# An LSTM over strided windows: the batch moved innermost in the state, and each layer cut along time instead of batch

## The chip, the cores and the metric

One core of a Trainium2 chip runs the whole kernel. The metric is the device time of one execution in microseconds (us). TensorE is called PE here, VectorE DVE, ScalarE ACT, GpSimd POOL; SP issues the loads and stores.

## The reference, cut to what matters

Four graph layers follow each other on x (16 batches, 512 nodes, 128 features), each with a residual and a layer norm. The change is in the second one. It makes two graph convolutions with a ReLU each and then, for p = 1 to 4 (the skip), runs an LSTM of its own weights over windows of p neighbouring nodes and writes the last state of each window back at the window's last node:

```python
h = relu(einsum('ts,bsh->bth', adj, x @ Wg0 + bg0))
h = relu(einsum('ts,bsh->bth', adj, h @ Wg1 + bg1))
for p in range(1, MAX_SKIP + 1):
    nw = Tv // p
    wins = h[:, :nw * p, :].reshape(Bv * nw, p, Hd)
    last = _lstm_last(Wih[p - 1], Whh[p - 1], bih[p - 1], bhh[p - 1], wins)
    idx = jnp.arange(nw) * p + (p - 1)
    h = h.at[:, idx, :].set(last.reshape(Bv, nw, Hd))
```

A step of the LSTM is g = x_t Wih + h Whh + bias, split into the gates i, f, g, o; then c = sigmoid(f) c + sigmoid(i) tanh(g) and h = sigmoid(o) tanh(c). The first step of a window has h = c = 0, so it needs neither Whh nor the gate f.

## The kernel before

The part that the change touches is the function dilated (line 622). It takes the 16 batches in four groups of four (GB = 4); the groups are a hardware loop of three rounds and a last one written out. Features lie on the 128 partitions, nodes along the free dimension. All products are made in three matmuls (products, line 94) from a high and a low half of each operand: high x high (L96), high x low (L97), low x high (L98).

**Steps.** LSTM (line 581) lists the 22 steps of a group, called k here: (p, s, q, w, gates), where s is the step inside the window, q the chunk and w the number of windows. With p = 1 a chunk is one batch of 512 windows (k = 0 to 3). For p = 2, 3, 4 there are two chunks of two batches each, and s runs outside q: k = 4 to 7, 8 to 13, 14 to 21, with 512, 340 and 256 columns a step.

**Tiles.** h_s (trace: d_h_split) holds the state of all nodes, as high and low half, `[P, 2, GB, N]`: batch outside, node inside. A step reads the columns s, s + p, s + 2p, ... of its batches (windows, line 602) as the moving operand; its last step (s = p - 1) writes back in the same pattern. In between, the state of a chunk lies gap-free in cell_s (d_cell_split). ps (d_banks) is eight PSUM banks: a ring of six for the gates and two for the convolutions.

**One step.** PE makes for each gate three matmuls with Wih on h_s and, from s = 1 on, three with Whh on cell_s; the Whh ones wait for the state of step k - 2, the same chunk (line 1014). ACT takes tanh of each gate (L880), DVE combines (L948, L954, L959), ACT takes the state's tanh (L886), and DVE makes h (L927) and splits it into the high half (L930) and the low half (L932). PE waits for the low half. DVE and ACT do the steps strictly one behind the other, so DVE's output of step k - 1 precedes its first instruction of step k.

**Units.** The two convolutions of a group are 16 units, numbered 0 to 15: four stages of four batches. A unit is 12 matmuls of 512 columns in stages 0 and 2, 16 of 128 columns in stage 1 and 4 of 512 in stage 3; ACT copies its bank to a high half, DVE makes the low half, and a unit waits for the low half of the unit two before. Units 12 to 15 (stage 3) of a group write h_s and are made at its start, mixed with steps 0 to 3. Units 0 to 11 of the next group, numbered 16 to 27, are spread over this one: UNITS_AT (line 658) puts eight of them at the even steps 6 to 20, in front of the Whh matmuls, and TAIL puts four at the end. The last group has none.

**End of a group.** PE turns h_s back (L1028: h_s is the stationary operand, the identity the moving one), 8 matmuls a batch. Batches 0 and 1 wait for step 20, batches 2 and 3 for step 21, since those are the two chunks. DVE adds the residual (L966), takes the norm's statistics, POOL the root, and DVE writes x (L147).

Of the kernel before, what the change touches and what calls it, by code (L numbers as in the profile page):

```python
# [20 lines left out]
F32R = mybir.dt.float32r  # L21
# [559 lines left out]
def lstm_steps():  # L581

    steps = [(1, 0, b, N, "igo") for b in range(GB)]
    for p in range(2, SKIPS + 1):
        steps += [(p, s, q, N // p, "igfo" if s else "igo") for s in range(p) for q in range(2)]
    return steps
# [12 lines left out]
def windows(tile, k):  # L602

    p, s, q, w, _ = LSTM[k]
    if p == 1:
        return tile[:, q]
    return tile[:, 2 * q:2 * q + 2, s:s + p * (w - 1) + 1:p]


def flat(tile, k):  # L610

    p, s, q, w, _ = LSTM[k]
    if p == 1:
        return tile
    return tile[:, 0:2 * w].rearrange("p (b w) -> p b w", b=2)


def columns(k):
    return LSTM[k][3] * (1 if LSTM[k][0] == 1 else 2)


def dilated(nc, d, x):
# [6 lines left out]
    with ExitStack() as ctx:  # L629
# [27 lines left out]
        assert GATES % RING == 0 and K == 22  # L657
        UNITS_AT = {6: 0, 8: 1, 10: 2, 12: 3, 14: 4, 16: 5, 18: 6, 20: 7}
        TAIL = ((8,), (9,), (10,), (11,))
# [38 lines left out]
        def unit_hi(act, g, n):  # L698

            stage, b = n // GB % 4, n % GB  # L700
            bank = ps[:, RING + n % 2]
            wait(act, conv_ready, g, n)
            if stage == 1:
                act.activation(h1_s[:, b, 0], bank.rearrange("p (c d) -> p c d", c=C), ACT.Relu
                               ).then_inc(conv_hi.sem, 1)
            elif stage == 3:
                act.activation(h_s[:, 0, b], bank, ACT.Relu).then_inc(conv_hi.sem, 1)
            else:
                act.copy(ax_s[:, b, 0], bank).then_inc(conv_hi.sem, 1)

        def unit_lo(dve, g, n):

            stage, b = n // GB % 4, n % GB
            bank = ps[:, RING + n % 2]
            wait(dve, conv_hi, g, n)
            if stage == 1:
                ins = dve.scalar_tensor_tensor(h1_s[:, b, 1], bank.rearrange("p (c d) -> p c d", c=C), 0.0,
                                               f(h1_s[:, b, 0]), ALU.max, ALU.subtract)
            elif stage == 3:
                ins = dve.scalar_tensor_tensor(h_s[:, 1, b], bank, 0.0, f(h_s[:, 0, b]), ALU.max, ALU.subtract)  # L720
            else:
                ins = dve.tensor_tensor(ax_s[:, b, 1], bank, f(ax_s[:, b, 0]), ALU.subtract)
            ins.then_inc(conv_lo.sem, 1)
# [116 lines left out]

        h_s = sb("d_h_split", [P, 2, GB, N], F32R)
        cell_s = sb("d_cell_split", [P, 2, 2, N], F32R)
# [28 lines left out]
        def _(act):  # L871
# [17 lines left out]
            def body(g, ahead):  # L889
                unit_hi(act, g, OUT_STAGE)  # L890
                for k in range(K):
                    if k < GB - 1:
                        unit_hi(act, g, OUT_STAGE + k + 1)
                    if k >= GB:
# [19 lines left out]
        def _(dve):  # L914
# [19 lines left out]
            def body(g, ahead):  # L934
                unit_lo(dve, g, OUT_STAGE)
                for k in range(K):
                    p, s, q, _, _ = LSTM[k]
                    w = columns(k)
                    gk = gates[:, k % 2]
                    if k < GB - 1:  # L940
                        unit_lo(dve, g, OUT_STAGE + k + 1)
                    if k >= GB:
# [39 lines left out]
        def _(pe):  # L982
            credit(pe, gate_ready, turned)

            def body(g, ahead):
                unit(pe, g, OUT_STAGE)
                for k in range(K):
                    p, s, q, _, names = LSTM[k]
                    if k < GB - 1:
                        unit(pe, g, OUT_STAGE + k + 1)  # L990
                    if s == 0 and ahead and k in UNITS_AT:
                        unit(pe, g, 4 * GB + UNITS_AT[k])

                    if p == 1:
                        wait(pe, conv_lo, g, OUT_STAGE + q)
                    elif s == 0:
                        wait(pe, h2_lo, g, 2 * q + 1 if p == 2 else k - 2)
                    for gate in names:
                        n = gate_number(k, gate)
                        cols = slice(GATE[gate] * D, (GATE[gate] + 1) * D)  # L1000
                        out = ps[:, n % RING, 0:columns(k)]
                        out = out if p == 1 else out.rearrange("p (b w) -> p b w", b=2)
                        if n < GB:
# [7 lines left out]
                    if s:  # L1011
# [3 lines left out]
                        for gate in names:  # L1015
# [5 lines left out]
                                     ).then_inc(gate_ready.sem, 1)  # L1021
                for b in range(GB):
                    if b % 2 == 0:
                        wait(pe, h2_lo, g, K - 2 + b // 2)
                    for c in range(C):
                        cols = slice(c * P, (c + 1) * P)
                        for h in range(2):
                            last = pe.matmul(ps[:, b, cols], h_s[:, h, b, cols], ident_r[:], start=h == 0, stop=h == 1)  # L1028
                    last.then_inc(turned.sem, 1)
                    if ahead:  # L1030
                        for u in TAIL[b]:
                            unit(pe, g, 4 * GB + u)
# [914 lines left out]
```

## Time and profile before

| | us |
|---|---|
| median of three runs | 1640.51 (1640.17 to 1640.64) |
| span of the profiled execution | 1639.4 |
| PE busy in it | 1477.5 (90%) |
| DVE busy | 896.3 (55%) |
| ACT busy | 576.9 (35%) |
| POOL busy | 282.2 (17%) |

The page's chain that ended last starts at about 1120 us, so it says nothing of the LSTM, whose first gate matmul starts at 437.4 us and whose last norm ends near 954 us. For that stretch the timelines of PE and DVE are the views to read: each row is an instruction, with its start, its duration, and in brackets the idle time of the engine ahead of it and what ended it. Matmuls overlap, so the time that one takes of PE is the distance to the next one's start.

### The profile page before, as it was taken

Reading aid. Unit: us, or ns where it says so; the run is one execution under the profiler, and the core shown is the slowest. Engines: PE = TensorE matmul, PEld = TensorE weight load, DVE = VectorE, ACT = ScalarE, POOL = GpSimd, SP = SyncE. Lnnn points to the kernel's source line nnn. Section 1 sums busy time; section 2 is a strip of 40 time slices with the busy share of each in tenths; the row PEclk is TensorE's granted clock in tenths of the full one; section 3 lists DMA queues with packets and bytes.
Section 4 is the critical chain, followed back from the end, with each engine's and each line's share of the span. In section 5 each row is a group of like instructions: output and inputs, shape, how many; then the busy total and the mean of one; then the engine's idle time right before and its main releaser. Section 6 shows DMA issues by size and latency. Waiting matters only on the chain. (4 is left out here: it accounts for less than half of the span.)

```text
span 1639.4 us, 25733 instructions
## 1 busy us (share of the span) xinstructions
PE 1477.5 (90%) x8096; PEld 1257.9 (77%) x8096; DVE 896.3 (55%) x2586; ACT 576.9 (35%) x1079; POOL 282.2 (17%) x333
## 2 busy tenths in 40 slices
PE   5899999995999899989999919674999999999997
PEld 4688988884768767957966818573799999999997
DVE  6623343434545655665574573594556556556553
ACT  2211202111444354344444404321444444444443
POOL 0054334213100200020010033152011111121001
PEclk9999999997899999999999959875899999999998
DMA  6010000002000000000000020001322222222210
GB/s 165 0 33 20 13 13 26 0 0 83 1 1 1 1 0 0 0 0 0 0 0 1 1 98 1 1 0 39 78 58 66 58 64 61 64 54 66 61 43 14
DMA packets 39354, 48.45 MB, mean 30 GB/s; under 512 B 5495, under 2 KB 23421, under 8 KB 39037
## 3 DMA queue, kind: packets, MB, share of 16 engines
q1 hardware_dynamic: 39292, 47.69, 11.6%
q8 instruction: 32, 0.52, 0.1%
q14 instruction: 30, 0.24, 0.0%
HBM read 18.31 MB, written 4.19 MB: 14 GB/s over the span
## 5 line engine op out<-in xcount | busy, mean ns | idle before, releaser
L1816 PEld LDWEIGHTS t_banks<-t_v,t_prob 128*128 128x128 f32 x2048 | 269.5, 192 | 22.0
L1702 DVE CUSTOM_DVE_ANT_0 t_masked<-t_banks,t_mask 128x512 f32<-128x512 f32 x256 | 176.2, 690 | 136.0 <-PE t_banks L1786 136.0
L1816 PE MATMUL t_banks<-t_v,t_prob 128*128 128x33 f32 x2048 | 250.5, 267 | 0.0
L1641 ACT ACTIVATE t_prob<-t_banks 128x512 f32<-128x512 f32 x256 | 153.1, 598 | 187.1 <-PE t_banks L1805 186.9
L880 ACT ACTIVATE d_gates<-d_banks,d_gate_bias 128x256 f32<-128x256 f32 (+2 forms) x312 | 163.1, 567 | 109.7 <-PE d_banks L98 106.1
L96 PE MATMUL d_banks<-d_h_split,d_wih_split 128*128 128x256 f32 (+2 forms) x312 | 149.5, 479 | 14.4 <-DVE d_h_split L720 10.6
L98 PE MATMUL d_banks<-d_h_split,d_wih_split 128*128 128x256 f32 (+2 forms) x312 | 148.9, 477 | 0.0
L97 PE MATMUL d_banks<-d_h_split,d_wih_split 128*128 128x256 f32 (+2 forms) x312 | 148.8, 477 | 0.0
L1803 PE MATMUL t_banks<-t_stack 98*128 98x512 f32 x256 | 117.3, 458 | 0.4 <-ACT t_stack L1668 0.4
L134 POOL TENSOR_SCALAR ln_var_eps<-ln_mean_var 128x4 f32<-128x4 f32 x48 | 13.0, 271 | 587.2 <-DVE ln_mean_var L126 587.2
L1786 PE MATMUL t_banks<-t_stack 96*128 96x512 f32 x256 | 103.3, 406 | 0.0
L1805 PE MATMUL t_banks<-t_mask_t,t_ident_r 128*128 128x512 f32 x256 | 101.7, 397 | 0.0
L96 PEld LDWEIGHTS d_banks<-d_h_split,d_wih_split 128*128 128x128 f32 x312 | 64.6, 207 | 46.5 <-issue 15.4
L147 DVE TENSOR_SCALAR x_all<-ln_sum,ln_mean_var,ln_rstd 128x128 f32 (+1 forms) x256 | 74.2, 354 | 33.9 <-POOL ln_rstd L139 33.4
L98 PEld LDWEIGHTS d_banks<-d_h_split,d_wih_split 128*128 128x128 f32 x312 | 65.8, 211 | 27.0 <-issue 13.6
L97 PEld LDWEIGHTS d_banks<-d_h_split,d_wih_split 128*128 128x128 f32 x312 | 64.7, 207 | 22.0 <-issue 10.8
L1627 POOL TENSOR_TENSOR ln_sum<-x_all,t_o_all 128x512 f32<-128x512 f32 x16 | 20.5, 1280 | 346.5 <-DVE t_o_all L1765 346.5
L504 ACT CAST base_split<-ps_base 128x512 fp32r<-128x512 f32 x32 | 18.8, 588 | 156.8 <-PE ps_base L98 156.8
L927 DVE SCALAR_TENSOR_TENSOR d_h<-d_gates,d_tc 128x512 f32<-128x512 f32 (+2 forms) x88 | 48.0, 545 | 44.8 <-ACT d_tc L886 44.8
L139 POOL TENSOR_TENSOR ln_rstd<-ln_var_eps,ln_power 128x4 f32<-128x4 f32 x64 | 67.7, 1058 | 11.8 <-POOL ln_var_eps L134 8.9
L98 PE MATMUL ps_z<-g_split,base_split 128*128 128x384 f32 x192 | 64.3, 335 | 0.0
L96 PE MATMUL ps_z<-g_split,base_split 128*128 128x384 f32 x192 | 64.3, 335 | 0.0
(347 smaller groups left out, 3302.9 us busy)
## 6 DMA issues: line engine op xcount, KB each, us to landing
t_stack<-t_qk SPq DMA_DIRECT2D x192, 128.0 KB, 2.4
x_all<-in_x SPq DMA_DIRECT2D x16, 256.0 KB, 5.4
xt<-in_xT SPq DMA_DIRECT2D x16, 256.0 KB, 2.6
out<-x_all SPq DMA_DIRECT2D x16, 256.0 KB, 2.3
s_adjt<-in_adjT SPq DMA_DIRECT2D x1, 1024.0 KB, 5.5
s_adj<-in_adj SPq DMA_DIRECT2D x1, 1024.0 KB, 7.8
d_at<-in_adjT SPq DMA_DIRECT2D x1, 1024.0 KB, 5.3
d_wih<-in_WihT SPq DMA_DIRECT2D x1, 1024.0 KB, 5.1
```

What stands on the lines that cost most here:

```text
L96: pe.matmul(out, lhs[0], rhs[0], start=start, stop=False)
L97: pe.matmul(out, lhs[0], rhs[1], start=False, stop=False)
L98: return pe.matmul(out, lhs[1], rhs[0], start=False, stop=stop)
L139: pool.tensor_tensor(self.rstd[:, k, :], self.var_eps[:, k, :], self.power[:], ALU.pow).then_inc(self.rooted.sem, 1)
L147: last = dve.tensor_scalar(out(c), self.sum[:, k, c, :], self.mean_var[:, k, c, 0:1], self.rstd[:, k, c:c + 1], ALU.subtract, ALU.mult)
L880: act.activation(gates[:, k % 2, GATE[gate], 0:columns(k)], ps[:, n % RING, 0:columns(k)], ACT.Tanh, bias=gate_b[:, p - 1, GATE[gate]:GATE ...
L1641: act.activation(prob[:, m % 4, c], ps[:, T + t % 2], ACT.Exp, scale=-1.0).then_inc(exp_done.sem, 1)
L1702: dve.tensor_tensor_reduce(masked[:, t % 2], ps[:, S + t % 2], mask[:, c], 1.0, -BIG, ALU.add, ALU.min, low[:, m % 4, c:c + 1]).then_inc(m ...
L1786: pe.matmul(ps[:, S + t % 2], stack[0:96, j, h, 0, c * P:(c + 1) * P], stack[0:96, j, h, 1], start=True, stop=True).then_inc(s_ready.sem, 1)
L1803: pe.matmul(ps[:, T + t % 2], stack[:, j, h, 1, c * P:(c + 1) * P], stack[:, j, h, 0], start=True, stop=False)
L1805: pe.matmul(ps[:, T + t % 2], ident_r[:], mask_t[:, c], start=False, stop=True).then_inc(t_ready.sem, 1)
L1816: last = pe.matmul(ps[:, O + m % 2, q * (DH + 1):(q + 1) * (DH + 1)], prob[:, m % 4, c, q * P:(q + 1) * P], v_w[:, j, c, h], start=c == 0, ...
```

## The change

Three things change together.

1. h_s becomes `[P, 2, N, GB]`: node outside, batch inside. A window's element is now four adjacent values, the four batches.
2. A chunk is a run of nodes over all four batches: a quarter of the nodes for p = 1, a half for the others. The numbers of columns stay 512, 512, 340 and 256, and so do the numbers of steps, gates and matmuls.
3. What depends on the cut is moved. Step 0 needs all four batches, so units 12 to 15 are made in a row ahead of it, and unit 16 (unit 0 of the next group) moves from step 6 to step 0, behind them. At the end no batch is whole before step 21: after step 20 the first halves of batches 0 and 1 are turned and unit 24 is made, the rest follows after step 21.

```diff
-    steps = [(1, 0, b, N, "igo") for b in range(GB)]
+    steps = [(1, 0, q, N // GB, "igo") for q in range(GB)]
     for p in range(2, SKIPS + 1):
-        steps += [(p, s, q, N // p, "igfo" if s else "igo") for s in range(p) for q in range(2)]
+        steps += [(p, s, q, N // p // 2, "igfo" if s else "igo") for s in range(p) for q in range(2)]
...
-    if p == 1:
-        return tile[:, q]
-    return tile[:, 2 * q:2 * q + 2, s:s + p * (w - 1) + 1:p]
+    first = q * p * w + s
+    return tile[:, first:first + p * (w - 1) + 1:p]
...
-    return tile[:, 0:2 * w].rearrange("p (b w) -> p b w", b=2)
+    return tile[:, 0:columns(k)].rearrange("p (w b) -> p w b", b=GB)
...
-        UNITS_AT = {6: 0, 8: 1, 10: 2, 12: 3, 14: 4, 16: 5, 18: 6, 20: 7}
+        UNITS_AT = {0: 0, 8: 1, 10: 2, 12: 3, 14: 4, 16: 5, 18: 6, 20: 7}
...
-                act.activation(h_s[:, 0, b], bank, ACT.Relu).then_inc(conv_hi.sem, 1)
+                act.activation(h_s[:, 0, :, b], bank, ACT.Relu).then_inc(conv_hi.sem, 1)
...
-                ins = dve.scalar_tensor_tensor(h_s[:, 1, b], bank, 0.0, f(h_s[:, 0, b]), ALU.max, ALU.subtract)
+                ins = dve.scalar_tensor_tensor(h_s[:, 1, :, b], bank, 0.0, f(h_s[:, 0, :, b]), ALU.max, ALU.subtract)
...
-        h_s = sb("d_h_split", [P, 2, GB, N], F32R)
+        h_s = sb("d_h_split", [P, 2, N, GB], F32R)
...
-                unit(pe, g, OUT_STAGE)
+                for b in range(GB):
+                    unit(pe, g, OUT_STAGE + b)
                 for k in range(K):
                     p, s, q, _, names = LSTM[k]
-                    if k < GB - 1:
-                        unit(pe, g, OUT_STAGE + k + 1)
                     if s == 0 and ahead and k in UNITS_AT:
                         unit(pe, g, 4 * GB + UNITS_AT[k])
 
-                    if p == 1:
-                        wait(pe, conv_lo, g, OUT_STAGE + q)
-                    elif s == 0:
+                    if k == 0:
+                        wait(pe, conv_lo, g, OUT_STAGE + GB - 1)
+                    elif p > 1 and s == 0:
                         wait(pe, h2_lo, g, 2 * q + 1 if p == 2 else k - 2)
...
+                wait(pe, h2_lo, g, K - 2)
+                for b in range(2):
+                    turn(b, 0)
+                if ahead:
+                    for u in TAIL[0]:
+                        unit(pe, g, 4 * GB + u)
+                wait(pe, h2_lo, g, K - 1)
+                for b in range(GB):
+                    if b >= 2:
+                        turn(b, 0)
+                    turn(b, 1).then_inc(turned.sem, 1)
+                    if ahead and b:
                         for u in TAIL[b]:
                             unit(pe, g, 4 * GB + u)
```

turn(b, half) is two of a batch's four turning blocks, four matmuls, now with `h_s[:, h, cols, b]` as the stationary operand. ACT's and DVE's parts of the units move with PE's.

The start of the last group on ACT, before: the rectified copies of units 12 to 15 (L707) stand between the gates' tanh (L880). The other name in brackets is the semaphore waited for.

```order
L707 ACTIVATE d_h_split<-d_banks 128x512 [waits d_conv_ready] x2
L880 ACTIVATE d_gates<-d_banks,d_gate_bias 128x512 [waits d_gate_ready,d_h2_done]
L880 ACTIVATE d_gates<-d_banks,d_gate_bias 128x512 [waits d_gate_ready] x2
L707 ACTIVATE d_h_split<-d_banks 128x512 [waits d_conv_ready]
L880 ACTIVATE d_gates<-d_banks,d_gate_bias 128x512 [waits d_gate_ready,d_h2_done]
```

And after, where these lines are L703 and L876:

```order
L703 ACTIVATE d_h_split<-d_banks 128x512 [waits d_conv_ready] x4
L876 ACTIVATE d_gates<-d_banks,d_gate_bias 128x512 [waits d_gate_ready,d_h2_done]
L876 ACTIVATE d_gates<-d_banks,d_gate_bias 128x512 [waits d_gate_ready] x2
L876 ACTIVATE d_gates<-d_banks,d_gate_bias 128x512 [waits d_gate_ready,d_h2_done]
L876 ACTIVATE d_gates<-d_banks,d_gate_bias 128x512 [waits d_gate_ready]
```

All four copies are now ahead of the first gate; in the groups before the last, unit 16's copy stands behind them too.

The end of the last group on PE, before: the last products of step 21, then the turns.

```order
L96 MATMUL d_banks<-d_cell_split,d_whh_split 128x256
L97 MATMUL d_banks<-d_cell_split,d_whh_split 128x256
L98 MATMUL d_banks<-d_cell_split,d_whh_split 128x256
L1028 MATMUL d_banks<-d_ident_r,d_h_split 128x128 [waits d_h2_lo]
L1028 MATMUL d_banks<-d_ident_r,d_h_split 128x128 x15
L1028 MATMUL d_banks<-d_ident_r,d_h_split 128x128 [waits d_h2_lo]
L1028 MATMUL d_banks<-d_ident_r,d_h_split 128x128 x15
```

And after:

```order
L96 MATMUL d_banks<-d_cell_split,d_whh_split 128x256
L97 MATMUL d_banks<-d_cell_split,d_whh_split 128x256
L98 MATMUL d_banks<-d_cell_split,d_whh_split 128x256
L1018 MATMUL d_banks<-d_ident_r,d_h_split 128x128 [waits d_h2_lo]
L1018 MATMUL d_banks<-d_ident_r,d_h_split 128x128 x7
L1018 MATMUL d_banks<-d_ident_r,d_h_split 128x128 [waits d_h2_lo]
L1018 MATMUL d_banks<-d_ident_r,d_h_split 128x128 x23
```

Of 32 turning matmuls 16 stood ahead of the wait for step 21, now 8 do, and no batch is complete among them.

## Rows read from the trace of the kernel before

**Rows 1.** The page's first line.

```profile
span 1639.4 us, 25733 instructions
```

**Rows 2.** PE timeline, first group: start, duration, engine, line, operation, operands.

```profile
468.80 0.62 PE L96 MATMUL d_banks<-d_h_split,d_wih_split 128*128 128x512 f32 x1
...
474.21 0.43 PE L96 MATMUL d_banks<-d_cell_split,d_whh_split 128*128 128x512 f32 x1
...
477.00 0.39 PE L96 MATMUL d_banks<-d_at_split,d_x_split 128*128 128x512 f32 x1
...
479.80 0.46 PE L96 MATMUL d_banks<-d_h_split,d_wih_split 128*128 128x340 f32 x1
...
493.64 0.46 PE L96 MATMUL d_banks<-d_h_split,d_wih_split 128*128 128x340 f32 x1
...
497.25 0.34 PE L96 MATMUL d_banks<-d_cell_split,d_whh_split 128*128 128x340 f32 x1
...
499.15 0.46 PE L96 MATMUL d_banks<-d_h_split,d_wih_split 128*128 128x340 f32 x1
...
524.90 0.39 PE L96 MATMUL d_banks<-d_h_split,d_wih_split 128*128 128x256 f32 x1
...
527.66 0.30 PE L96 MATMUL d_banks<-d_cell_split,d_whh_split 128*128 128x256 f32 x1
...
529.10 0.39 PE L96 MATMUL d_banks<-d_h_split,d_wih_split 128*128 128x256 f32 x1
```

**Rows 3.** Groups by shape over the LSTM: count, busy us, mean ns, idle before.

```profile
L97 PE MATMUL d_banks<-d_h_split,d_wih_split 128*128 128x512 f32 x104 | 56.6, 544 | 0.0
```

**Rows 4.** DVE timeline: steps 2 and 3, then skips 3 and 4 of the last group.

```profile
449.23 0.69 DVE L948 SCALAR_TENSOR_TENSOR d_state<-d_gates 128x512 f32<-128x512 f32 x1 [0.23 <-ACT d_gates L880]
449.84 0.68 DVE L927 SCALAR_TENSOR_TENSOR d_h<-d_gates,d_tc 128x512 f32<-128x512 f32 x1
...
451.63 0.68 DVE L927 SCALAR_TENSOR_TENSOR d_h<-d_gates,d_tc 128x512 f32<-128x512 f32 x1
...
894.59 0.51 DVE L948 SCALAR_TENSOR_TENSOR d_ig<-d_gates 128x340 f32<-128x340 f32 x1 [1.89 <-ACT d_gates L880]
...
897.70 0.51 DVE L932 TENSOR_TENSOR d_cell_split<-d_h,d_cell_split 128x340 fp32r<-128x340 f32 x1
...
928.54 0.43 DVE L948 SCALAR_TENSOR_TENSOR d_ig<-d_gates 128x256 f32<-128x256 f32 x1 [1.11 <-ACT d_gates L880]
...
929.43 0.43 DVE L959 SCALAR_TENSOR_TENSOR d_state<-d_fc,d_ig 128x256 f32<-128x256 f32 x1
...
931.20 0.43 DVE L932 TENSOR_TENSOR d_cell_split<-d_h,d_cell_split 128x256 fp32r<-128x256 f32 x1
```

**Rows 5.** Timelines, last group: unit 12's split, steps 4 and 8, last split.

```profile
838.08 1.28 DVE L720 SCALAR_TENSOR_TENSOR d_h_split<-d_banks,d_h_split 128x512 fp32r<-128x512 f32 x2
...
851.31 0.70 PE L96 MATMUL d_banks<-d_h_split,d_wih_split 128*128 128x512 f32 x1
...
876.33 0.46 PE L96 MATMUL d_banks<-d_h_split,d_wih_split 128*128 128x340 f32 x1
...
939.70 0.61 DVE L932 TENSOR_TENSOR d_h_split<-d_h,d_h_split 128x256 fp32r<-128x256 f32 x1
```

**Rows 6.** Timelines from first group to second, then busy times and clock by stretch.

```profile
436.57 0.69 DVE L720 SCALAR_TENSOR_TENSOR d_h_split<-d_banks,d_h_split 128x512 fp32r<-128x512 f32 x1 [2.72 <-ACT d_h_split L707]
...
549.47 1.00 PE L1028 MATMUL d_banks<-d_ident_r,d_h_split 128*128 128x128 f32 x8
...
552.19 0.63 DVE L932 TENSOR_TENSOR d_h_split<-d_h,d_h_split 128x256 fp32r<-128x256 f32 x1
...
570.00 1.28 DVE L720 SCALAR_TENSOR_TENSOR d_h_split<-d_banks,d_h_split 128x512 fp32r<-128x512 f32 x2
...
570.81 0.79 PE L96 MATMUL d_banks<-d_h_split,d_wih_split 128*128 128x512 f32 x1 [3.28 <-DVE d_h_split L720]
...
571.00:577.00 6.00, 6.00 (x15) 4.67 (x16) 1.83 (x2) 2.32 (x4) 4.13 (x5) 0.54 0.00 0
```

The columns of the last row are the stretch and its length, then PE, PEld, DVE, ACT and POOL busy (with counts), the granted clock, and the DMAs' share and rate.

More of the change, by code:

```diff
@@ L604, in windows @@
     p, s, q, w, _ = LSTM[k]
-    if p == 1:
-        return tile[:, q]
-    return tile[:, 2 * q:2 * q + 2, s:s + p * (w - 1) + 1:p]
+    first = q * p * w + s
+    return tile[:, first:first + p * (w - 1) + 1:p]
 def flat(tile, k):
-    p, s, q, w, _ = LSTM[k]
-    if p == 1:
-        return tile
-    return tile[:, 0:2 * w].rearrange("p (b w) -> p b w", b=2)
+    return tile[:, 0:columns(k)].rearrange("p (w b) -> p w b", b=GB)
 def columns(k):
-    return LSTM[k][3] * (1 if LSTM[k][0] == 1 else 2)
+    return LSTM[k][3] * GB
 def dilated(nc, d, x):
@@ L889, in body @@
             def body(g, ahead):
-                unit_hi(act, g, OUT_STAGE)
+                for b in range(GB):
+                    unit_hi(act, g, OUT_STAGE + b)
                 for k in range(K):
-                    if k < GB - 1:
-                        unit_hi(act, g, OUT_STAGE + k + 1)
                     if k >= GB:
@@ L934, in body @@
             def body(g, ahead):
-                unit_lo(dve, g, OUT_STAGE)
+                for b in range(GB):
+                    unit_lo(dve, g, OUT_STAGE + b)
                 for k in range(K):
@@ L939, in body @@
                     gk = gates[:, k % 2]
-                    if k < GB - 1:
-                        unit_lo(dve, g, OUT_STAGE + k + 1)
                     if k >= GB:
@@ L985, in body @@
             def body(g, ahead):
-                unit(pe, g, OUT_STAGE)
+                for b in range(GB):
+                    unit(pe, g, OUT_STAGE + b)
                 for k in range(K):
                     p, s, q, _, names = LSTM[k]
-                    if k < GB - 1:
-                        unit(pe, g, OUT_STAGE + k + 1)
                     if s == 0 and ahead and k in UNITS_AT:
                         unit(pe, g, 4 * GB + UNITS_AT[k])
-                    if p == 1:
-                        wait(pe, conv_lo, g, OUT_STAGE + q)
-                    elif s == 0:
+                    if k == 0:
+                        wait(pe, conv_lo, g, OUT_STAGE + GB - 1)
+                    elif p > 1 and s == 0:
                         wait(pe, h2_lo, g, 2 * q + 1 if p == 2 else k - 2)
@@ L1000, in body @@
                         cols = slice(GATE[gate] * D, (GATE[gate] + 1) * D)
-                        out = ps[:, n % RING, 0:columns(k)]
-                        out = out if p == 1 else out.rearrange("p (b w) -> p b w", b=2)
+                        out = flat(ps[:, n % RING], k)
                         if n < GB:
@@ L1021, in body, with turn @@
                                      ).then_inc(gate_ready.sem, 1)
[L1022 to L1025, printed above, removed]
+                def turn(b, half):
+                    for c in (2 * half, 2 * half + 1):
                         cols = slice(c * P, (c + 1) * P)
                         for h in range(2):
-                            last = pe.matmul(ps[:, b, cols], h_s[:, h, b, cols], ident_r[:], start=h == 0, stop=h == 1)
-                    last.then_inc(turned.sem, 1)
-                    if ahead:
+                            last = pe.matmul(ps[:, b, cols], h_s[:, h, cols, b], ident_r[:], start=h == 0, stop=h == 1)
+                    return last
+                wait(pe, h2_lo, g, K - 2)
[5 more added lines that the diff above has]
+                wait(pe, h2_lo, g, K - 1)
+                for b in range(GB):
+                    if b >= 2:
+                        turn(b, 0)
+                    turn(b, 1).then_inc(turned.sem, 1)
+                    if ahead and b:
                         for u in TAIL[b]:
```

## The prediction

> **What bounds the kernel now.** I read the page's first line for the span, the PE timeline of the LSTM stretch, and then the DVE timeline beside it for what would be late next. The profiled execution spans 1639.4 us [rows 1]. The diff touches only the LSTM part, which runs from about 437 us to 954 us: four groups of four batches, 22 steps each. In it PE is almost never idle; its longest wait in the first three groups, 3.3 us, is at a group's start, for DVE's split of the last convolution [rows 6]. So there a shorter PE instruction shortens the time until another engine's chain is late.
>
> Look in the PE timeline at the distance from one matmul's start to the next, not at the duration printed [rows 2]. Twelve matmuls on d_h_split with 512 columns (skip 2) take 474.21 - 468.80 = 5.41 us, 0.451 each; the next twelve, of the same size on d_cell_split, take 477.00 - 474.21 = 2.79 us, 0.2325 each. With 340 columns (skip 3) it is 3.61/12 = 0.301 against 1.90/12 = 0.158, with 256 (skip 4) 2.76/12 = 0.230 against 1.44/12 = 0.120. Per column that is 0.88 to 0.90 ns against 0.45 to 0.47 ns. The two kinds differ in one thing: d_cell_split is read element after element, d_h_split with a step of 2, 3 or 4 elements. The step's size makes no difference; having one doubles the price.
>
> **The change, part by part.**
> *Reads of windows.* After the change a window is four adjacent elements (the four batches), then a jump. No row shows a moving operand in such runs. Bounds: nothing gained (0.451, 0.301, 0.230) and the whole of it (0.2325, 0.158, 0.120). I take the whole: per column the price is one of two values, whatever the step, as if two elements were fetched together when they are adjacent, and a run of four is two such pairs. Each group has 14 gates at skip 2, 22 at skip 3, 30 at skip 4, three matmuls each (at 512 columns the row counts 104 first products, 48 of them of skip 1 and 56 = 4 x 14 of skip 2 [rows 3]): 42 x 0.2185 + 66 x 0.143 + 90 x 0.110 = 9.2 + 9.4 + 9.9 = 28.5 us of PE, 114 us in four groups.
>
> A row and a rule differ here. The step-2 read is 8 bytes apart and costs double [rows 2]. The Trainium skill, page Advanced Engine Details and Errata, section SBUF Cachelines, says that a read runs at full speed once it has two hits on a 16-byte line. The step-2 read has those two and is slow all the same, so the row decides; for the new layout, with four hits a line, the Trainium skill's rule too gives full speed. If that rule held, something else slowed skip 2; the rivals take that up.
>
> *Start of a group.* Zero is T, the end of DVE's split of unit 12: 436.57 + 0.69 = 437.3 in the first group, 570.7 in the second [rows 6]. Before, PE goes on with gates at 570.81. Now units 14, 15 and 16 come first. After that pause of 3.3 us the clock reads 0.54 of full, the lower of its two levels for nearly all of the stretch [rows 6], so at some 0.43 us a matmul units 14 and 15 take 3.4; unit 16's twelve start there and end at full clock at 7.2. Stage-3 splits now write with a step of four. At 256 columns a low split written with a step takes 0.61 us [rows 5] against 0.43 [rows 4], so for 512 I take +0.4 (bounds 0 and 0.5), 0.2 of it on this path: the gates begin at G = T + 7.4 (T + 5.5 at full clock). Unit 16's input comes from POOL, whose order has it first in the group and behind nothing but the norm's roots, so it is there before PE asks.
> From G it is DVE's chain: the first two states end by G + 4.3, then four steps of state 0.61 and output 1.79 [rows 4] = 2.40 each, so step 5 starts at G + 13.9, with PE idle 1.1 before step 4 and 2.3 before step 5. Then step 5 (9 matmuls, 2.1), steps 6 and 7 (48 x 0.2325 = 11.2), unit 17 (479.80 - 477.00 = 2.8 [rows 2]): step 8 at G + 30.0. In the first group, at full clock, that is T + 35.5 against 479.80 - 437.3 = 42.5 before [rows 2, 6]. Saved: 7.0 of 9.2, taken for all three, since the slow clock after the pause was there before too.
>
> *Skips 3 and 4, groups with units.* PE: 114 matmuls x 0.158 = 18.0, two units 5.6, unit 20 (sixteen of 0.11, as the turns: eight in 1.00 with the last one's flight [rows 6]) 1.8: 25.4. DVE's loop of one step at skip 3 is 898.21 - 894.59 = 3.62 [rows 4], PE's 24 x 0.158 = 3.8 and its units above that, so PE is still the bound. At skip 4: 162 x 0.120 = 19.4, three units 5.4, a wait of 0.6 before step 15, and 3.4 from the first turn's place on PE to the last split (552.82 - 549.47 [rows 6]): 28.8, with rounding. Together 54.2, before 552.82 - 479.80 = 73.0 [rows 2, 6]. Saved: 18.8 of 19.3.
>
> *End of a group.* Before, batches 0 and 1 are turned while DVE is on the last step. Now no batch is whole until the last split; four matmuls and their flight, and 0.4 of unit 8 still running, come first: +1.05. What follows is DVE's own 17.9 us (552.82 to 570.7 [rows 6]), which hides that PE turns later; the stepped split adds 0.4. Turning reads weights with a step of four; loads are paced like the 128-column matmuls themselves, so I take nothing for it (bound: 0.11 x 4 on the path). Lost: 1.45.
>
> Three groups: 3 x (7.0 + 18.8 - 1.45) = 73.05.
>
> *The last group* has no units to fill gaps, so DVE's loop decides. T is 838.08 + 0.69 = 838.8, step 8 starts 876.33 - 838.8 = 37.5 later [rows 5]; now 5.4 (units 14 and 15 at the low clock, and the last one's two splits) + 13.9 + 2.1 + 11.2 = 32.6, saved 4.9. Skips 3 and 4 took 940.31 - 876.33 = 64.0 [rows 5]. After: step 9 waits until 31.2 past G, 2.8 of PE idle; DVE's loop at skip 4 is 931.63 - 928.54 = 3.09, and 2.2 where the first two instructions fall away (the state begins at 929.43) [rows 4]; at skip 3 by the same ratio 2.6. Skip 3: 4 x 3.62 + 2 x 2.6 + 0.9 of PE's and ACT's lead = 20.6. Skip 4: 6 x 3.09 + 2 x 2.2 + 0.4 for stepped writes + 2.8 of leads before steps 14 to 16 = 26.1. Together 46.7, saved 17.3. End -1.05. Group: 21.2.
>
> Sum: 73.05 + 21.2 - 0.4 (first stepped split) = 93.9, say 94.0. The profiled span is 1639.4, the median of three runs 1640.5, 1.1 more. So 1639.4 - 94.0 = 1545.4, and with the 1.1 some **1546 us**.
>
> **The rivals.**
> 1. *The read in runs of four gains nothing, and the order's cost stays: slower.* If it is any jump in the pattern that costs double, all 114 us remain. Lost: three ends of 1.45 and one of 1.05, the first stepped split 0.4, starts of 0.3, 0.2 and 1.0, and in the last group 5.4 + 9.45 = 14.85 from T to step 4 against 851.31 - 838.8 = 12.5 [rows 5], 2.35. That is 9.7 us more than 1640.5: 1650. It decides from the point at which the pitch at 512 columns stays above 0.43. For it: no row shows a short run at full speed, and skip 2 alone could be explained by its second pattern dimension (what the Trainium skill's rule would leave as its cause). Against: the price per column is the same at steps 2, 3 and 4. Chance 0.07.
> 2. *Half the gain:* one more fetch for each jump, three in place of two, pitch three quarters of the old. That is 57 us of PE, which then stays the bound, less the costs above: 1639.4 - 57 + 9.7 + 1.1 = 1593. Chance 0.08. If skip 2 alone kept its price: 37 us less gained, 1583. The Trainium skill's rule would allow that, by a cause of skip 2's own. Chance 0.03.
> 3. *The clock falls between skips 1 and 2.* Two idles, 1.1 and 2.3, with 2.1 of work between, look a little like the 3.3 ahead of the 0.54 [rows 6]. Then step 6's first matmuls run at 0.43: +2.4 a group, 10 us: 1556. Chance 0.12.
>
> **How the numbers follow.** Forecast at full read speed with the clock held: 0.70. With rival 3, 0.82 lie in a band whose own errors are my walk of DVE's chain (some 2 us a group either way, 8) and the stepped writes (a run of four may be written as fast as a row, -0.3 us twice a group). Range 1534 to 1563. Rivals 1 and 2 (0.18) are outside. A measurement tells 0.2%, 3.3 us, from no change. Faster 0.92, same 0.01, slower 0.07.
>
> **What would show it.** PE timeline: pitch on d_h_split at skips 2, 3, 4 near 0.23, 0.158, 0.12 (right); 0.45, 0.30, 0.23 (rival 1). PE's waits: new ones on d_h_split's low split before steps 4, 5 and 15, and in the last group before step 9. DVE: first sum of a group starting 1 us after the last split; the four splits at a group's start 0.4 us longer. Group periods, T to T: 570.7 - 437.3 = 133.4 before [rows 6], about 109 after. Granted clock below 0.8 some 15 us after T would be rival 3. I am wrong by a step if PE's pitch is as forecast and periods stay above 114.

## The result and the profile after

| | us |
|---|---|
| before, median of 4 runs beside the changed kernel | 1640.58 (1640.17 to 1640.83) |
| after, median of 4 runs | 1566.65 (1566.01 to 1568.35) |
| ratio | 0.955, 95% interval 0.9536 to 0.9563 |
| forecast | 1546, range 1534 to 1563 |

Faster, as forecast, but 20.7 us slower than the number and 3.7 us outside the range. The profiled span of after, which answers to [rows 1]:

```profile
span 1565.5 us, 25727 instructions
```

**The reads came out as forecast.** PE timeline of after, first group, which answers to [rows 2]: the first of twelve matmuls at skips 2, 3 and 4, and the first of what follows them.

```profile
467.43 0.39 PE L96 MATMUL d_banks<-d_h_split,d_wih_split 128*128 128x512 f32 x1
...
470.23 0.39 PE L96 MATMUL d_banks<-d_cell_split,d_whh_split 128*128 128x512 f32 x1
...
475.78 0.31 PE L96 MATMUL d_banks<-d_h_split,d_wih_split 128*128 128x340 f32 x1
...
485.39 0.31 PE L96 MATMUL d_banks<-d_h_split,d_wih_split 128*128 128x340 f32 x1
...
487.23 0.32 PE L96 MATMUL d_banks<-d_cell_split,d_whh_split 128*128 128x340 f32 x1
...
508.81 0.28 PE L96 MATMUL d_banks<-d_h_split,d_wih_split 128*128 128x256 f32 x1
...
510.27 0.28 PE L96 MATMUL d_banks<-d_cell_split,d_whh_split 128*128 128x256 f32 x1
```

The pitches are 2.80/12 = 0.233, 1.84/12 = 0.153 and 1.46/12 = 0.122 us (forecast 0.2325, 0.158, 0.120). Step 8 starts at 475.78 and the last split ends at 529.84 (below): 54.06 us against 54.2 forecast. The row for [rows 3] fell from 544 to 400 ns:

```profile
L97 PE MATMUL d_banks<-d_h_split,d_wih_split 128*128 128x512 f32 x104 | 41.6, 400 | 0.0
```

**What came out late is the rest of a group.** DVE and PE timelines of after, from unit 12's split in the first group to the second group's first gates, which answer to [rows 6] (x2 is two instructions in one row):

```profile
437.99 2.05 DVE L716 SCALAR_TENSOR_TENSOR d_h_split<-d_banks,d_h_split 128x512 fp32r<-128x512 f32 x2 [3.21 <-ACT d_h_split L703]
...
526.99 2.08 PE L1018 MATMUL d_banks<-d_ident_r,d_h_split 128*128 128x128 f32 x8 [0.23 <-DVE d_h_split L927]
528.91 0.45 PE L96 MATMUL d_banks<-d_at_split,d_h_split 128*128 128x512 f32 x1
...
529.41 0.43 DVE L927 TENSOR_TENSOR d_h_split<-d_h,d_h_split 128x256 fp32r<-128x256 f32 x1
532.93 0.69 DVE L960 SCALAR_TENSOR_TENSOR ln_sum<-d_banks,x_all 128x512 f32<-128x512 f32 x1 [3.09 <-PE d_banks L1018]
...
546.82 4.70 DVE L147 TENSOR_SCALAR x_all<-ln_sum,ln_mean_var,ln_rstd 128x128 f32 x8
551.44 2.09 DVE L716 SCALAR_TENSOR_TENSOR d_h_split<-d_banks,d_h_split 128x512 fp32r<-128x512 f32 x2
...
552.58 0.79 PE L96 MATMUL d_banks<-d_ax_split,d_wg_split 128*128 128x512 f32 x1 [4.42 <-DVE d_h_split L716]
...
561.56 0.40 PE L96 MATMUL d_banks<-d_h_split,d_wih_split 128*128 128x512 f32 x1
```

Eight turns (L1018) take 2.08 us where they took 1.00, DVE then waits 3.09 us for the first turned batch, a stage-3 split (L716) takes 1.08 (mean of sixteen) where it took 0.69, and the second group's gates start 9.07 us after T = 552.49. ACT's stage-3 write takes 1.085 (mean of sixteen) where it took 0.60; one row of before and one of after:

```profile
435.94 0.60 ACT L707 ACTIVATE d_h_split<-d_banks 128x512 fp32r<-128x512 f32 x1 [2.82 <-PE d_banks L695]
...
554.69 1.10 ACT L703 ACTIVATE d_h_split<-d_banks 128x512 fp32r<-128x512 f32 x1 [5.41 <-PE d_banks L691]
```

From such rows come the times of the four groups, in us. T is the end of unit 12's split, as in the prediction; where a row holds two splits, half of its length is taken, which is 0.03 to 0.05 us short of that end. E is the end of a group's last split. The forecast is the time of before less what the prediction took off.

| stretch | forecast | after |
|---|---|---|
| first T | 437.7 | 439.0 |
| T to first gate, first / later full groups | 5.5 / 7.4 | 6.5 / 9.07, 9.07 |
| T to step 8, full groups | 35.5, 37.5, 36.4 | 36.8, 39.4, 39.4 |
| step 8 to E, full groups | 54.2 | 54.06, 54.04, 54.07 |
| E to next T | 19.3, 19.3, 17.8 | 22.65, 22.64, 20.06 |
| last group: T to step 8, step 8 to E | 32.7, 46.7 | 34.6, 48.0 |

The excess is 1.3 + 6.2 - 0.5 + 9.0 + 1.9 + 1.3 = 19.2 us, and 0.3 at the last group's first sum (1.28 us behind E, 0.97 by the forecast): nearly all of the 20.1 that the span is over 1545.4. The ends of groups carry almost half. The 1.3 of the first T can't be put down to the change: the kernel of "The accesses by themselves" below runs the same instructions up to the end of its last group, and its first T is at 437.7. The periods from T to T are 113.5, 116.1 and 113.5 us; the prediction's sign of a wrong step was above 114 with the pitches as forecast. Four rows of granted clock in after (the columns are the stretch, its length, PE busy with its count, the clock, and the DMAs' share and rate) show where PE ran at the lower of its two levels:

```profile
551.00:557.00 6.00, 3.85 (x9) 0.50 0.00 0
557.00:561.00 4.00, 4.00 (x10) 0.53 0.00 0
...
803.00:807.00 4.00, 4.00 (x12) 0.57 0.00 0
840.00:844.00 4.00, 2.90 (x13) 0.58 0.00 0
```

The first two stand behind the pause of 4.42 us. The third is rival 3's place: in the last group the pauses before steps 4 and 5 (1.12 and 2.06 us) are followed by a fall, though not in the three full groups. In the trace of the kernel of "The accesses by themselves" the same two pauses are 1.11 and 2.06 us, and no fall follows them:

```profile
803.00:807.00 4.00, 4.00 (x19) 1.00 0.00 0
```

So where the clock falls differs between two executions of the same instructions.

### The profile page after: what moved, and what is told of

It reads as the page before. It is cut to its first block and busy times, and to the rows that moved or that the text cites. A ratio compares the mean times of both kernels' runs of the same rounds, so it can differ in the third digit from the quotient of the medians.

```text
span 1565.5 us, 25727 instructions
## 1 busy us (share of the span) xinstructions
PE 1384.6 (88%) x8096; PEld 1228.0 (78%) x8096; DVE 897.4 (57%) x2586; ACT 580.0 (37%) x1079; POOL 283.1 (18%) x333
## 5 line engine op out<-in xcount | busy, mean ns | idle before, releaser
L876 ACT ACTIVATE d_gates<-d_banks,d_gate_bias 128x256 f32<-128x256 f32 (+2 forms) x312 | 158.9, 566 | 27.8 <-PE d_banks L98 23.2
L96 PE MATMUL d_banks<-d_h_split,d_wih_split 128*128 128x256 f32 (+2 forms) x312 | 105.9, 339 | 23.1 <-DVE d_h_split L927 18.4
L98 PE MATMUL d_banks<-d_h_split,d_wih_split 128*128 128x256 f32 (+2 forms) x312 | 103.9, 333 | 0.0
L97 PE MATMUL d_banks<-d_h_split,d_wih_split 128*128 128x256 f32 (+2 forms) x312 | 103.7, 332 | 0.0
L96 PEld LDWEIGHTS d_banks<-d_h_split,d_wih_split 128*128 128x128 f32 x312 | 59.9, 192 | 33.8 <-DVE d_h_split L927 9.9
L882 ACT ACTIVATE d_tc<-d_state 128x512 f32<-128x512 f32 (+2 forms) x88 | 45.2, 514 | 56.4 <-DVE d_state L953 37.9
L98 PE MATMUL ps_z<-g_split,base_split 128*128 128x384 f32 x192 | 64.3, 335 | 0.0
L96 PE MATMUL ps_z<-g_split,base_split 128*128 128x384 f32 x192 | 64.3, 335 | 0.0
L97 PE MATMUL ps_z<-g_split,base_split 128*128 128x384 f32 x192 | 64.2, 334 | 0.0
```

What stands on the lines that cost most here:

```text
L96: pe.matmul(out, lhs[0], rhs[0], start=start, stop=False)
L97: pe.matmul(out, lhs[0], rhs[1], start=False, stop=False)
L98: return pe.matmul(out, lhs[1], rhs[0], start=False, stop=stop)
L876: act.activation(gates[:, k % 2, GATE[gate], 0:columns(k)], ps[:, n % RING, 0:columns(k)], ACT.Tanh, bias=gate_b[:, p - 1, GATE[gate]:GATE ...
```

## The experiments

Theory A: the missing 20 us are accesses with a step of four other than the matmuls' moving reads. Theory B: the order itself costs more than forecast. The clock (theory C) came in when the first results did not add up.

**The order alone.** Old layout, new steps (the writes and turns follow the layout):

```diff
-        h_s = sb("d_h_split", [P, 2, N, GB], F32R)
+        h_s = sb("d_h_split", [P, 2, GB, N], F32R)
...
-    return tile[:, first:first + p * (w - 1) + 1:p]
+    rows = tile[:, :, first:first + p * (w - 1) + 1:p]
+    return rows.rearrange("p b w -> p w b") if p == 3 else rows
```

> The new order in the old layout: h_s is [P, 2, GB, N] as before the change, and a step is again a run of time over all four batches (read as four rows, each with a step of p; the reads of skip 3 go batch by batch inside a window). Everything that the order changes is kept, the stage-3 writes and the turns are contiguous as before. The moving reads cost double again (pitch 0.45, 0.30, 0.23 us at skips 2, 3, 4), so PE is the bound. Rival 1 of the prediction put the price of the new order at 9.7 us in this case, of which 4 x 0.4 to 4 x 0.6 were stepped writes: 1648 to 1650. Theory A: as computed, 1643 to 1652. Rival B (the order costs some 20 us more than forecast): 1660 to 1672.

Measured 1646.6 us, ratio 1.0034 (1.002 to 1.0049). It lies in theory A's band: where PE is the bound, the order costs some 6 us, and E to T is 18.7 us in the first two groups (17.9 in before). Theory B as a plain price of the order is out. This is also what rival 1 would have been.

**Stage-3 writes on adjacent elements.**

```diff
-                act.activation(h_s[:, 0, :, b], bank, ACT.Relu)
+                act.activation(rows(0, b), bank, ACT.Relu)
...
+            return h_s[:, h].rearrange("p n b -> p (n b)")[:, b * N:(b + 1) * N]
```

> The changed kernel with one edit: the stage-3 convolution writes each batch as 512 adjacent elements of h_s (batch b into the b-th block of 512), where the changed kernel writes it with a step of four. The values land in other places, so the LSTM computes on a permuted input; counts, sizes and every other access are the same. Theory A (the missing 20 us are step-of-four accesses other than the matmuls' moving reads): ACT's activation comes back from 1.085 to about 0.60 us and DVE's split from 1.077 to about 0.69; each group gains 0.85 on the way to T (one of each) and about 1.5 between T and its first gate, so 4 x 2.35 = 9.4: 1557. Rival B (the order itself, cut in time with four units up front, costs more than forecast, whatever the writes): the waits before the first gates stay as long, gain under 3 us: 1564 to 1567.

Measured 1567.5 us (ratio 0.9547, 0.9531 to 0.9563): nothing gained, which is the rival's number without its mechanism. The instructions did what theory A said, 597 ns on ACT and 686 on DVE, and the first gate of the second group came 7.21 us after T in place of 9.07. The gain is gone by step 8: from first gate to step 8 a full group takes 31.8 us where after takes 30.3. PE timeline and clock of this kernel in the second group:

```profile
569.26 0.49 PE L96 MATMUL d_banks<-d_h_split,d_wih_split 128*128 128x512 f32 x1 [1.27 <-DVE d_h_split L930]
...
573.76 0.49 PE L96 MATMUL d_banks<-d_h_split,d_wih_split 128*128 128x512 f32 x1 [2.13 <-DVE d_h_split L930]
```

```profile
574.00:578.00 4.00, 4.00 (x12) 0.58 0.00 0
690.00:694.00 4.00, 4.00 (x12) 0.58 0.00 0
```

and the same stretches of after, with pauses of 1.18 and 2.14 us:

```profile
574.00:578.00 4.00, 2.20 (x10) 1.00 0.00 0
690.00:694.00 4.00, 2.14 (x9) 1.00 0.00 0
```

So rival 3's fall happens here in every group. Nearly equal pauses are followed by a fall in one kernel and not in the other, and, as shown above, in one execution and not in another; what tips it no run here shows.

**Turns from adjacent elements.**

```diff
-... h_s[:, h, cols, b], ident_r[:] ...
+... h_s[:, h].rearrange("p n b -> p (n b)")[:, b * N + c * P:b * N + (c + 1) * P], ident_r[:] ...
```

> The changed kernel with one edit: the turns at a group's end load their weights from 128 adjacent elements of h_s (block c of the b-th 512) in place of 128 elements with a step of four. It turns other elements, so the output is a permuted one; counts and sizes are the same, and what it reads is complete at the same splits. Theory A: eight turns take 1.0 us again in place of 1.9 to 2.1 (pitch 0.105 in place of 0.21 us), the first sum of a group starts about 1.0 to 1.2 us after the last split in place of 3.09, and DVE's stretch from there to T is some 0.5 shorter: 4 x 2.0 + 3 x 0.5 = 9.5, so 1557. Rival B (turning after the last split costs this much because DVE is the bound there anyway and the order put it late): gain under 3 us, 1564 to 1567.

Measured 1562.4 us (0.9512, 0.9496 to 0.9528), 4.2 below after, between theory A's 1557 and the rival's 1564. PE and DVE timelines of this kernel at the first group's end:

```profile
526.81 1.11 PE L1018 MATMUL d_banks<-d_ident_r,d_h_split 128*128 128x128 f32 x8 [0.22 <-DVE d_h_split L927]
...
531.41 0.69 DVE L960 SCALAR_TENSOR_TENSOR ln_sum<-d_banks,x_all 128x512 f32<-128x512 f32 x1 [1.75 <-PE d_banks L1018]
...
544.55 3.89 DVE L147 TENSOR_SCALAR x_all<-ln_sum,ln_mean_var,ln_rstd 128x128 f32 x8
```

E to T is 19.7, 19.7 and 18.2 us, which is the forecast's 19.3, 19.3 and 17.8 but for 0.4: the slow weight loads are all that went wrong there, 2.9 us where two full groups meet (1.35 directly, the rest because later turns make the last norm and unit 27 late). The fourth T came 9.4 us earlier than in after, and half of that was lost again in the last group, where the clock fell longer at the start and once more, behind the pause before step 9 (T to step 8 36.6 against 34.6, step 8 to E 51.1 against 48.0).

**Both at once.**

> The changed kernel with both edits of the first two experiments: stage-3 writes and the turns' weight loads on adjacent elements (output permuted, counts and sizes the same). Theory A (the stepped accesses outside the moving reads cost the whole of what is missing): both prices are gone, periods of 109 us, so close to the forecast: 1546 to 1551. Theory C (what an engine gives back there lengthens a pause of PE in front of steps 4, 5 or 9, the granted clock falls to 0.5 behind it, and some 1.6 us a time are lost again, as the trace of the kernel with flat writes shows at 574 to 578 and 690 to 695 us): the end of a group is 19.3 us from E to T as with flat turns, but the clock falls behind steps 4 and 5 in every group: 1558 to 1563.

Measured 1561.7 us (0.9518, 0.9502 to 0.9534): theory C's band, far from theory A's 1546 to 1551.

**Both, with the pauses filled.**

```diff
+            def hold(bank, count):
+                for i in range(count):
+                    pe.matmul(ps[:, bank], at_s[:, 0, i % C, 0:P], at_s[:, 0, 0], start=True, stop=True)
...
+                    if b == 2:
+                        hold(4, 16)
...
+                        if k in (4, 5):
+                            hold(RING + 1, {4: 4, 5: 8}[k])
```

> As the kernel with both flat accesses, and PE does useless matmuls in three of its pauses (512 columns, at_s by at_s into a bank that nothing reads before it is written again): 16 before unit 14 at a group's start, 4 before the wait of step 4, 8 before the wait of step 5. They are no longer than the pauses were at full clock. Theory C: the clock stays at 1.00 there, first gate 5.5 us after T, step 8 30.2 after that, periods of 109 us in all three groups and 1546 to 1551 in all. Theory A (clock of no account): the same as without them or, where they overrun a pause, slower: 1547 to 1565, whichever the kernel without them shows.

Measured 1551.3 us (0.9462, 0.9446 to 0.9478), 10.4 below the kernel without the useless matmuls, 0.3 above theory C's upper edge. Its clock where it was low in after (553 to 561) and in the kernel with flat writes (574 to 578):

```profile
553.00:557.00 4.00, 3.51 (x16) 1.00 0.00 0
557.00:561.00 4.00, 4.00 (x19) 1.00 0.00 0
...
574.00:578.00 4.00, 4.00 (x19) 1.00 0.00 0
```

Two falls are left, at some 547 to 550.5, ahead of T and behind a pause of 1.93 us, and at 806.5 to 810, behind the one of 2.89 us before step 9. The third period (T to T) is 107.9 us, below the forecast's 109, where the first is 112.1 and the second 111.0: in the first group the sixteen matmuls overrun the pause by some 2.9 us (first gate 8.47 after T in place of 5.57), and in the second the first gate comes 7.4 after T. That and a step 8 to E of 48.4 in the last group leave it 5 above 1546.

**The useless matmuls alone.**

> The changed kernel, its computation untouched, with the useless matmuls alone: 16 before unit 14, 4 before step 4's wait, 8 before step 5's wait. Theory C: the 3.8 us of PE time that the clock of 0.50 to 0.55 costs after each start of the second and third group are not lost; first gate 6.5 us after T there as in the first group in place of 9.07, 2.6 twice and perhaps 1.5 in the last group: 1559 to 1562. Rival: PE's slow matmuls there lie beside the splits of units 13 to 15 anyway and nothing is gained: 1566 to 1568.

Measured 1565.5 us (0.9542, 0.9526 to 0.9558), not told from after (1566.65): below the rival's band and above theory C's. They do what they should in groups 2 and 3 (first gate 6.52 and 6.49 us after T), but the first group pays 2.0 us for the overrun, and in the last the clock still falls three times (from 784, 818 and 839 us on), and that group is 2.1 us longer than in after.

**Unit 17 before step 4.**

```diff
-        UNITS_AT = {0: 0, 8: 1, 10: 2, 12: 3, 14: 4, 16: 5, 18: 6, 20: 7}
+        UNITS_AT = {0: 0, 4: 1, 10: 2, 12: 3, 14: 4, 16: 5, 18: 6, 20: 7}
```

> The changed kernel with one number changed: unit 17 stands before step 4 in place of step 8. PE is idle for 1.3 us before step 4 and 2.1 before step 5, waiting for DVE's low splits; the unit's 2.8 us fit in there, and leave the stretch to step 8. Output untouched. If the order alone is to blame for these pauses: each of three groups 2.8 shorter, 8.4 in all, 1557 to 1560. Rival: the unit's split on DVE (0.69) and its copy on ACT come into the chain of steps 3 to 5 and push the pause behind them: 1561 to 1566.

Measured 1567.9 us (0.9558, 0.9542 to 0.9574): no gain, outside both bands. First gate to step 8 is 27.5 us, 2.8 less, as computed. But the unit's old place had been hiding a wait; PE timeline of this kernel, second group, step 9:

```profile
593.79 0.41 PE L96 MATMUL d_banks<-d_h_split,d_wih_split 128*128 128x340 f32 x1 [2.90 <-DVE d_h_split L927]
```

**Pairs of batches innermost.** The reads become runs of two, nearly on before's order (units 13 and 14 stand before step 0, unit 15 before step 1), and the writes and turns get a step of two:

```diff
-        h_s = sb("d_h_split", [P, 2, GB, N], F32R)
+        h_s = sb("d_h_split", [P, 2, GB // 2, N, 2], F32R)
```

> Another layout: h_s is [P, 2, 2 pairs, N, 2], the two batches of a pair innermost, and the steps of skips 2 to 4 cover a pair of batches over all nodes as before the change; skip 1's four steps are half the nodes of a pair (512 adjacent elements). Units 12, 13 and 14 come before step 0 and unit 15 before step 1, the rest of the order is that of before. Moving reads are runs of two, the stage-3 writes and the turns' weight loads have a step of two. If two adjacent elements are fetched together (Theory A, the prediction's reading), the pitch is again 0.2325, 0.158 and 0.120; stage-3 writes stay at 0.6 to 0.7 us or reach 0.9, batches 0 and 1 are turned under the last step, and the period of a group is some 107 to 109 us: 1530 to 1545. If a run must be four long for the full rate (rival), the pitches stay at 0.45, 0.30 and 0.23 and it takes 1635 to 1645; half-way 1590.

Measured 1646.5 us (1.003, 1.0018 to 1.0041): the rival, 1.5 us above its band. PE timeline of this kernel at skip 2:

```profile
469.81 0.61 PE L96 MATMUL d_banks<-d_h_split,d_wih_split 128*128 128x512 f32 x1
...
475.23 0.43 PE L96 MATMUL d_banks<-d_cell_split,d_whh_split 128*128 128x512 f32 x1
```

5.42/12 = 0.452: a run of two gains nothing. The prediction's "as if two elements were fetched together when they are adjacent" was the wrong reason for a right number.

**The accesses by themselves**, twelve matmuls to a line behind the last group, such as

```diff
+                for i in range(12): pe.matmul(ps[:, 4, 0:512].rearrange("p (w b) -> p w b", b=4), wih_s[:, 0, 0, 0:P], runs(H, 2, 128, 8, 4), start=True, stop=True)
```

> The changed kernel, with measurements behind the last group; the time of the whole says nothing. PE: 12 matmuls of 512 columns each on h_s as adjacent elements (also one and two elements on), with a step of 2, 4 and 8, in runs of 2 (every 4, 8, 6), of 4 (every 8, also one and two elements on; every 6; every 5), of 8 (every 16); then 16 weight loads of 128 columns each with steps 1, 2, 4, 8, 3. ACT and DVE: writes of 512 elements with steps 1, 2, 4, 8 and in runs of 2 and 4, DVE also reading its second operand with a step. Theory: the moving read costs 0.2325 a matmul where four adjacent elements can be had at once, that is for runs of 4 and 8 that begin at a multiple of four, and 0.45 for all runs of 2 and all steps; runs that begin one or two elements on tell whether the multiple matters (0.45 if it does) or only the length. Weight loads: pitch 0.105 for adjacent ones, 0.21 for every step above 1. Writes: ACT 0.60 and DVE 0.43 for a copy of adjacent elements, 1.08 with step 4; with a step of 2 as fast as adjacent ones. Rival: what decides is the number of dimensions of the pattern, then step 2, 4, 8 are equal to each other but runs differ from them whatever their length.

PE timeline of this kernel: runs of four every eight (L1170), the same two elements on (L1171), one on (L1172); then sixteen weight loads each with steps 1, 2 and 4.

```profile
911.82 2.98 PE L1170 MATMUL d_banks<-d_h_split,d_wih_split 128*128 128x512 f32 x12
...
914.64 5.60 PE L1171 MATMUL d_banks<-d_h_split,d_wih_split 128*128 128x512 f32 x12
...
920.05 5.63 PE L1172 MATMUL d_banks<-d_h_split,d_wih_split 128*128 128x512 f32 x12
...
942.49 1.90 PE L1178 MATMUL d_banks<-d_ident_r,d_h_split 128*128 128x128 f32 x16
944.22 2.05 PE L1179 MATMUL d_banks<-d_ident_r,d_h_split 128*128 128x128 f32 x16
946.11 3.94 PE L1180 MATMUL d_banks<-d_ident_r,d_h_split 128*128 128x128 f32 x16
```

Pitch from start to start, 512 columns: adjacent 0.230 to 0.237, wherever they begin; steps 2, 4, 8 0.43 to 0.46; runs of two every 4, 6, 8 0.45 to 0.46; runs of four every eight 0.235, begun one or two on 0.45; runs of four every six 0.342, every five 0.287; runs of eight every sixteen 0.234, two on 0.325. All but one fit one count to 3%: the aligned groups of four elements that are touched, each at the price of four adjacent elements, and never more than double. (Every six: three groups for eight elements, 1.5 x 0.2325 = 0.349; every five: five for sixteen, 0.291. The odd one is the run of eight two on: three groups for eight elements, 0.349, and it costs 0.325.) In the changed kernel each window is exactly one such group. The rival, the number of dimensions, is out: aligned runs of four and runs of four two on have the same dimensions. For the weight loads the expectation was wrong in part: step 2 costs 0.118, not 0.21.

The Trainium skill, page Advanced Engine Details and Errata, section SBUF Cachelines, asks for two hits on a 16-byte line. For the moving read the rows differ: step 2 and aligned runs of two have two hits and cost double. For writes they agree: at 512 elements ACT takes 0.60 us adjacent, 0.64 with step 2, 1.10 with step 4; DVE's split 0.69, 0.69, 1.065, and 1.05 to 1.10 if only its second operand is read with step 4. Here are two rows of DVE's split writing with steps 2 and 4:

```profile
L1069 DVE SCALAR_TENSOR_TENSOR d_x_split<-d_banks,d_h 128x512 fp32r<-128x512 f32 x1 | 0.7, 693 | 0.0
...
L1081 DVE SCALAR_TENSOR_TENSOR d_x_split<-d_banks,d_h 128x512 fp32r<-128x512 f32 x1 | 1.1, 1065 | 0.0
```

**A better version.** First the units one place up, unit 24 into step 20 (`TAIL = ((), (9,), (10,), (11,))`):

> The changed kernel with the units each one place earlier: unit 17 before step 4, 18 at 8, 19 at 10 and so on, unit 24 at step 20 in place of between the turns. The stretch from step 8 to the last split keeps its seven units, so the pause of 2.9 us that unit 17's place left at step 8 in the experiment before is filled; the first sum no longer waits for unit 24 (E to first sum 1.3 us in place of 3.09), and one of DVE's splits leaves the end of the group. Per full group: 2.8 before step 8, 1.8 + 0.5 at the end, 5.1, of which some 1.6 may go back where a clock falls: 3 x 3.5 to 3 x 5.1 = 10.5 to 15.3, so 1551 to 1556. Rival (the pauses only move, as with unit 17 alone): 1562 to 1568.

1565.6 us (0.9541, 0.9522 to 0.9561): the rival. In the full groups the first sum comes 1.6 to 1.85 us after E, but DVE's chain and a clock fallen behind the new pauses at the end take it back (E to T 23.2, 22.1, 19.5). With useless matmuls in the pauses that are left:

> The same, and useless matmuls (512 columns, into a bank that nothing reads before it is written again) in the pauses that are left: 16 at the end of a full group, 3 before step 5; in the last group 4 before step 4, 8 before step 5, 11 before step 9, 9 before step 15. Theory C (the clock takes back what is gained): no stretch below 1.00 in groups 2 and 3, first gate 6.5 us after T in place of 9.07, another 2.5 a group and some 3 in the last: 1541 to 1548. Rival (only the units' places count): equal to the kernel without the useless matmuls, to 2 us.

1559.7 us (0.9506, 0.949 to 0.9522): 5.9 below, missing its band; most of it in the last group, whose steps then run at full clock (step 8 to E 46.8). In the full groups the clock still falls once behind each new pause at the end (from 530, 646 and 758.5 us on), and E to T stays at 23.4, 22.6 and 22.1. And with unit 24 back between the turns:

```diff
+        UNITS_AT = {0: 0, 4: 1, 8: 2, 10: 3, 12: 4, 14: 5, 16: 6, 18: 7}
...
+                            wait(pe, conv_lo, g, 4 * GB)
+                        hold(RING + (0 if ahead else 1), ({5: 3} if ahead else {4: 4, 5: 8, 9: 11, 15: 9}).get(k, 0))
...
+                if ahead:
+                    hold(4, 16)
```

> As the version before with the useless matmuls, but unit 24 stays between the turns, so that the steps from 10 on have five units (at 10, 12, 14, 16, 18) and three stand before step 8 (0, 4, 8): the unit that was pulled into the pauses before steps 4 and 5 now leaves PE's own stretch. Theory (PE bounds that stretch): 54.06 - 2.8 = 51.3 from step 8 to the last split in each full group, E to T 22.65 as in the changed kernel, periods of 110.7 and 1550 to 1556 in all. Rival (DVE's loop of 3.1 us a step takes over where steps 20 and 21 have no unit): 52.5 or more, 1556 to 1561.

1554.9 us (0.9469, 0.9453 to 0.9485), 12 below the changed kernel with its layout and output untouched. Step 8 to E is 51.4 and the periods 110.9, 110.8 and 110.6, as the theory said.

## Why the prediction missed

1. *Reads of windows:* right, 28.5 us a group at the pitches forecast, by a wrong reason (pairs show it). The bounds were honest; the reason would have misled for a layout of pairs by over 100 us.
2. *Skips 3 and 4, groups with units:* right, 54.06 against 54.2.
3. *End of a group* is the step that failed most: "loads are paced like the 128-column matmuls themselves, so I take nothing for it (bound: 0.11 x 4 on the path)". The pitch of a load with step four is 0.21 to 0.23, double, and the bound counted four loads where DVE waits for all that PE does in order: the early turns, a unit, four more turns. Lost 4.8 us, twice, and 3.75 in place of 1.45; with adjacent loads the stretch is as forecast to 0.4.
4. *Start of a group:* "for 512 I take +0.4 (bounds 0 and 0.5), 0.2 of it on this path". DVE's +0.4 was right (1.077 against 0.685); ACT's write of the same tile, +0.49, was left out of the sum, and it lies in series with DVE's. Writes cost 0.9 us of the first gate in the first group (6.5 against 5.6 with flat writes). In the second and third the clock costs 2.6 (9.07 against 6.5 with the useless matmuls alone), where the forecast had 1.9 (7.4 against 5.5). Together 1.0 in the first group and 1.7 in each later one. The clock was low for some 10.5 us behind a pause of 4.42 us, and for 7 and 4 behind 3.28 in before; but the pause's length alone doesn't set it, for with flat turns two pauses of 3.6 us were followed by 7 and by 11 us, and first gates 7.4 and 9.3 after T.
5. *Rival 3* had the mechanism right, but named one place and all groups. In after it struck in the last group only, there and again in skip 4 (3.2 us of the excess lie in that group), and in another execution of the same instructions not there. In the experiments it decided whether a gain stayed: both flat accesses gave 4.9 us without filled pauses and 15.3 with them.
6. *The range* added errors of a chain walk, but no row for a weight load or an ACT write with a step of four, the two accesses the new layout makes worse.

What stays open: what makes one pause of some 2 us be followed by a fall and an equal one not, and what sets the length of a fall. The first T lay between 437.7 and 440.1 us in the traces of the changed kernel and its variants, with no order that the edits explain, so nothing is read from its 1.3.

## What to carry to other kernels

A layout is paid for at every access of the tile: for each engine's read, write and weight load, find its step and its price before summing. Count aligned groups of four fp32 elements for moving reads. Where PE stops being the bound, a microsecond saved elsewhere may come back as a pause, and the clock behind it; filling pauses with work, useless if need be, kept 10 us here in one kernel, 6 in another, and nothing that can be told in a third, where the first pause was overrun.

## What the hardware showed unexpectedly

- A run of four fp32 elements that begins one or two elements off a multiple of four costs as much as a step (0.45 against 0.235 us).
- A weight load of 128 columns takes 0.108 us adjacent, 0.118 with step 2, 0.234 with step 4, where a moving read with step 2 already costs double. When the clock fell to 0.50 in the middle of the sixteen with step 4, their pitch stayed at 0.233, while adjacent ones (begun one element on) took 0.213 at that clock.
- DVE's split with step four on output and second operand (1.077) costs no more than with either alone (1.065, 1.05 to 1.10).
- Shortening ACT's and DVE's four stage-3 writes by 0.4 to 0.5 us each changed the total by nothing that can be measured.
